# Routing phase of a fused decoder layer: the threshold search written out, identity products on TensorE beside it, and the first expert's gather issued earlier

## The diff under test

In the search, the hardware loop becomes 15 written-out rounds on VectorE and TensorE. The semaphore clears go, and so does the running factor `unit`, whose value is now a constant of each round. TensorE gets extra products of the identity with 512 columns of constants, written to PSUM bank 7 and read by nobody: two after each round's product, two after each of the next two small products, three after the transposes. VectorE now takes expert 0's row numbers right after expert 0's one-hot (TensorE starts on its first half), and waits until GpSimd has issued expert 0's four loads before it goes on to the one-hots of experts 1 to 4. TensorE does the row-number products of expert 1 after the turn of expert 0, and those of expert 2 after expert 0's up products. The row numbers of the first three experts go through banks 5, 6 and 7 (0, 1 and 2 before), so expert 0's down products, which write banks 6 and 7, wait for the third expert's row numbers.

```diff
-    unit = sb("unit", [P, 1])
...
+    oha_half, issued = sem("oha_half"), sem("issued")
...
     def rows_bank(e):
-        return e if e < AHEAD else 0
+        return (5, 6, 7)[e] if e < AHEAD else 0
...
         for e in range(TB):
             gather(e)
+            if e == 0:
+                nc.gpsimd.memset(onesL[:, 0:1], 1.0).then_inc(issued, 1)
...
-        c.link(nc.vector.memset(unit[:], float(1 << (TOP_BIT - 1))))
-        c.clear()
-
-
-        with dve.Fori(0, DIGITS) as i:
-            nxt = dve.snap(i + 1)
+        c.ready()
+        for i in range(DIGITS):
             c.link(TT(cand[:], thr[:].broadcast_to([P, 3]), step[:], ALU.bitwise_or))
             for k in range(3):
                 last = TS(junk[:, k], ES[:], cand[:, k:k + 1].bitcast(F32), None, ALU.is_ge, ALU.add,
                           accum_out=cnt[:, k:k + 1])
             last.then_inc(cnt_ready, 1)
             c.note(TS(step[:], step[:], 2, None, ALU.logical_shift_right))
-            dve.wait_ge(tot_ps, nxt)
+            dve.wait_ge(tot_ps, i + 1)
             c.link(TS(hits[:], ps[:, 1, 0:3], CAP - 0.5, None, ALU.is_ge, ALU.add, accum_out=digit[:]))
-            c.link(TS(digit_at[:], digit[:], unit[:], None, ALU.mult))
-            c.note(TT(thr[:], thr[:], digit_at[:], ALU.bitwise_or))
-            c.note(TS(unit[:], unit[:], 0.25, None, ALU.mult))
-            c.clear()
+            c.link(TS(digit_at[:], digit[:], float(1 << (TOP_BIT - 1 - 2 * i)), None, ALU.mult))
+            c.link(TT(thr[:], thr[:], digit_at[:], ALU.bitwise_or))
...
+                if f == 0 and e == 0:
+                    last.then_inc(oha_half, 1)
             last.then_inc(oha_ready, 1)
...
-        for e in range(AHEAD + 2):
+        one_hot(0)
+        row_numbers(0)
+        dve.wait_ge(issued, 1)
+        for e in range(1, AHEAD + 2):
             one_hot(e)
-            if 1 <= e <= AHEAD:
+            if 2 <= e <= AHEAD:
                 row_numbers(e - 1)
...
+        def full_array(count):
+
+            for _ in range(count):
+                mm(ps[:, 7, :], ident, con[:, 0:512], start=True, stop=True)
+
...
-        with pe.Fori(0, DIGITS) as i:
+        for i in range(DIGITS):
             pe.wait_ge(cnt_ready, i + 1)
             mm(ps[:, 1, 0:3], same_expert, cnt[:], start=True, stop=True).then_inc(tot_ps, 1)
+            full_array(2)
         pe.wait_ge(ties_ready, 1)
         mm(ps[:, 2, 0:1], same_expert, ties[:, 0:1], start=True, stop=True)
         mm(ps[:, 3, 0:1], before, ties[:, 1:2], start=True, stop=True).then_inc(ties_ps, 1)
+        full_array(2)
         pe.wait_ge(seln_ready, 1)
         mm(ps[:, 4, 0:1], before, seln[:], start=True, stop=True).then_inc(off_ps, 1)
+        full_array(2)
...
         last.then_inc(part_ps, 1)
+        full_array(3)
 
         def rows_of(e):
-            pe.wait_ge(oha_ready, e + 1)
+            if e:
+                pe.wait_ge(oha_ready, e + 1)
             if e >= AHEAD:
                 pe.wait_ge(tokT_sb, min(e - AHEAD + 2, E))
             for k in range(TILES):
                 f, s = divmod(k, SEG)
+                if e == 0 and s == 0:
+                    pe.wait_ge((oha_half, oha_ready)[f], 1)
...
         def turn(e):
             pe.wait_ge(gathered[e % TB], 16 * NSLOT * (e // TB + 1))
-            pe.wait_ge(idx_ready, min(max(e - 1, 0) + AHEAD, E))
+            if e > 1:
+                pe.wait_ge(idx_ready, min(e - 1 + AHEAD, E))
...
-        for e in range(AHEAD):
-            rows_of(e)
+        rows_of(0)
         pe.wait_ge(w_in, 16 * len(loads))
         turn(0)
+        rows_of(1)
...
+            if e == 0:
+                rows_of(2)
             if e + 1 < E:
                 turn(e + 1)
+            if e == 0:
+                pe.wait_ge(idx_ready, AHEAD)
```

## The program it belongs to

```python
n_tok = b * s                      # 4096
k = n_tok // E                     # 512 tokens per expert
xf = x.reshape(n_tok, h)           # layer-normed x
Sm = softmax(xf @ Wr + br)
G_t, idx_t = top_k(Sm.T, k)        # per expert
tokens = xf[idx]
mid = silu(einsum('keh,ehf->kef', tokens, Wu) + bu)      # f = 682
out = einsum('kef,efh->keh', mid, W_down) + b_down
y = zeros_like(xf).at[idx].add(G[..., None] * out)
x = x + y
```

## Where the time went without the edit

| what | value |
|---|---|
| median of 3 executions | 1954.16 us (1951.64 to 1961.92) |
| profiled execution, time / span | 1950.57 us / 1948.7 us |
| TensorE, VectorE, ScalarE, GpSimd busy | 81%, 66%, 40%, 10% of the span |
| search rounds, 15 | 1671.6 to 1721.2 us of the span |
| expert 0's four row loads issued; turned on TensorE | from 1743.71; from 1755.22 |
| up and down products of the 8 experts | 1758.4 to 1930.4 |
| granted TensorE clock, 1655 to 1760 us | 0.50 in every stretch read |
| the same, 1760 to 1762 / 1762 to 1764 / 1780 to 1900 | 0.58 / 1.00 / 1.00 |
| TensorE busy, 1680 to 1720 | 7.28 of 40 us |
| DMA share of 16 engines, 1680 to 1700 / 1700 to 1720 | 1.11 / 0.09 (the experts' weights) |

### One profiled run, no edit

One profiled execution on the slowest core, in us unless ns is written; L12 is line 12 of the kernel. 1 busy time (PEld: TensorE's weight loads), 2 busy tenths in 40 slices (PEclk: granted clock), 3 DMA queues, 4 the chain that ended last, 5 costly groups with the idle time before them and its releaser, 6 DMA issues. The chain is left out here.

```text
span 1948.7 us, 49034 instructions
## 1 busy us (share of the span) xinstructions
PE 1582.6 (81%) x20412; PEld 1090.3 (56%) x20412; DVE 1291.3 (66%) x3349; ACT 783.7 (40%) x1706; POOL 203.8 (10%) x205
## 2 busy tenths in 40 slices
PE   4368889898898989888898989898989776219996
PEld 2246566656565656565666656565656453116664
DVE  3666968696969696969686878777877523582311
ACT  2125353545454544444444444444545252002221
POOL 2010101010101010000000000000000000014552
PEclk7569797989898989898988899898989797559998
DMA  4001211112121303030303030303030312702232
GB/s 135 8 5 35 37 47 36 47 36 52 31 58 25 66 17 66 17 67 16 70 13 78 5 81 2 81 2 81 2 76 2 76 32 40 212 9 48 45 52 24
DMA packets 74436, 89.17 MB, mean 46 GB/s; under 512 B 12784, under 2 KB 67600, under 8 KB 70032
## 3 DMA queue, kind: packets, MB, share of 16 engines
q1 hardware_dynamic: 67968, 76.97, 17.8%
q0 software_dynamic: 6144, 8.52, 2.8%
q10 hardware_dynamic: 144, 0.88, 0.1%
HBM read 61.04 MB, written 25.30 MB: 44 GB/s over the span
## 5 line engine op out<-in xcount | busy, mean ns | idle before, releaser
L919 DVE TENSOR_TENSOR tmp<-A,T 128x30 f32<-128x30 f32 (+14 forms) x480 | 162.7, 339 | 14.0
L917 DVE TENSOR_TENSOR T<-T,tmp 128x30 f32<-128x30 f32 (+14 forms) x480 | 162.6, 339 | 13.5
L1310 PE MATMUL psB<-oT,w 128*128 128x256 f32 x512 | 122.0, 388 | 19.0 <-ACT gel L659 18.3
L1020 DVE TENSOR_REDUCE nmax<-psX 128x2 f32<-128x512 f32 x176 | 116.4, 685 | 28.6 <-PE psX L1366 28.1
L1317 PE MATMUL psB<-w,gel 128*128 128x256 f32 x512 | 118.8, 385 | 4.4 <-ACT gel L659 4.4
L931 DVE TENSOR_TENSOR U<-U,psB 32x256 f32<-32x256 f32 x112 | 46.9, 418 | 104.3 <-PE psB L1241 102.9
L1310 PEld LDWEIGHTS psB<-oT,w 128*128 128x128 f32 x512 | 95.2, 193 | 37.2 <-ACT gel L659 24.3
L1317 PEld LDWEIGHTS psB<-w,gel 128*128 128x128 f32 x512 | 94.7, 190 | 24.2 <-ACT gel L659 12.0
L499 POOL TENSOR_TENSOR bg<-gt,gam 128x32 f32<-128x32 f32 x16 | 4.0, 253 | 993.4 <-DVE gam L882 993.4
L1698 DVE TENSOR_TENSOR y<-ps,bdn 128x256 f32<-128x256 f32 x32 | 13.4, 419 | 137.9 <-PE ps L1775 137.9
L1275 PE MATMUL psB<-U,Ke 32*128 32x128 f32 x448 | 89.6, 325 | 12.9 <-DVE U L931 11.6
(11 more groups left out here) (302 smaller groups left out, 3885.1 us busy)
## 6 DMA issues: line engine op xcount, KB each, us to landing
q_stack<-q_scratch SPq DMA_DIRECT2D x128, 128.0 KB, 5.1
k_stack<-k_scratch SPq DMA_DIRECT2D x32, 384.0 KB, 5.2
k_scratch<-k_parts SPq DMA_DIRECT2D x96, 64.0 KB
q_scratch<-q_parts SPq DMA_DIRECT2D x96, 64.0 KB
wdn<-in_L_ffn_W_down SPq DMA_DIRECT2D x8, 640.0 KB
token_table<-hx SPq DMA_DIRECT2D x16, 264.0 KB, 2.2
xt<-in_x SPq DMA_DIRECT2D x16, 256.0 KB, 3.2
k_stack<-k_scratch SPq DMA_DIRECT2D x16, 256.0 KB, 6.2
```

Source lines behind the costliest of these rows:

```text
L917: ca.note(TT(T[:, s + 1:C, 0:m], T[:, s + 1:C, 0:m], t3, ALU.subtract))
L919: ca.note(TT(t3, A[:, s + 1:C, s:s + 1].broadcast_to([P, n, m]), T[:, s:s + 1, 0:m].broadcast_to([P, n, m]), ALU.mult))
L1020: nc.vector.tensor_reduce(nmax[:, half, :, k], ring_bank("s", h).rearrange("p (t s) -> p t s", s=S), AX.X, ALU.min).then_inc(max_ready, 1)
L1310: last = mm(psB[:, part % 2, m * S:(m + 1) * S], w1[:, c, fc * P:(fc + 1) * P], h2T[:, c, :], start=(c == 0), stop=(c == KC - 1))
```

## On the chip

New time over old: 0.9888, so faster.

| | before | changed |
|---|---|---|
| median of executions | 1952.9 us (4, 1944.04 to 1961.92) | 1930.37 us (4, 1925.97 to 1936.04) |
| ratio, 95% interval | 1 | 0.9888 (0.9861 to 0.9916) |
| profiled execution, time / span | 1950.57 / 1948.7 us | 1927.12 / 1925.3 us |
| first instruction of the second phase on TensorE | 1669.9 us | 1663.9 us |
| second phase, from there to the end | 278.8 us | 261.4 us |

What follows compares the result with a forecast made beforehand. A serial chain of small VectorE and TensorE steps, then the first gather, sets the end; -8 + 2.5 - 4 - 1.3 - 4.45 + 0.7 - 4.5 + 2.2 is about -17 us, 1 us given back: 1938 us, range 1931 to 1949.

Steps and rivals of the forecast that it cites:

- code loading: Instruction loading of the search's written-out rounds beside the weight loads: 1 us of the saving given back.
- Loop control: Search: next candidates start about 0.2 us after the threshold's OR, not 0.73 us; over 15 rounds minus 8 us.
- The clock: Search: two rounds bound by TensorE, plus 2.5 us; then halved products, minus 4 us, and small products behind, minus 1.3 us.
- The rival: Search: clock stays at 0.50, every round costs 4.1 us, plus 12 us, about 1959 us; slower given 0.06.
- The gather: Expert 0's gather: two one-hots leave the path, minus 4.45 us; row-number products plus 0.7 us; four issues minus 4.5 us.
- First up products: Up products after the gather: TensorE idles during the gather, so they stay at 10.47 us.
- its 2.2 us: Row-number products of experts 1 and 2 on TensorE's path, and expert 1's gather possibly late: plus 2.2 us.

## Review

### Why the prediction was right on the whole, and which of its terms were off

It forecast 1938 us, 17 us saved less 1 us for code loading; measured were 1930.37 us, 22 us saved, 0.6 us under the low end of the forecast range of 1931 to 1949; the measured ratio of 0.9888, applied to the 1954.16 us that the forecast started from, gives 1932.3 us, just inside it. The direction was right, and the saving within the phase that changed was right to 1.5 us (16 forecast, 17.4 measured). The main cause of the outcome: a serial stretch of some 90 us, in which VectorE, TensorE and GpSimd wait for each other, lost 8.6 us by writing out the rounds (hardware loop, semaphore clear and running factor gone) and, net, 6.2 us by the earlier and undisturbed gather. With each of these parts made alone the second phase took 270.2 and 272.6 us in place of 278.8; with both together it took 264.3 us, and the identity products took it to 261.4 us.

- **Loop control, forecast 8 us: right in size.** The step from a round's OR to the next candidates was read from the trace as 0.73 us, and a plain link as 0.2 us. Written out alone, the rounds fell from 3.32 to 2.75 us and the second phase by 8.6 us; 0.52 us of each round came from the step that was read, 0.05 us from the constant in place of the running factor, which was not in the forecast. Whether the loop itself or its semaphore clear costs more was not tried.
- **The clock, forecast 2.8 us net: right as a sum by luck, its terms wrong in size.** Forecast were two rounds of 4.1 us bound by TensorE (plus 2.5 us), then 0.3 us off each product of counts (minus 4 us), and 1.3 us in the small products behind. Measured: the first round stayed at 2.75 us, since its identity products come behind its own product, and only the second was long (3.66 us, plus 0.9 us). The product fell from 0.59 to 0.39 us, not by half: minus 2.6 us over 13 rounds. The stage behind fell by 1.05 us. These add up to minus 2.75 us because a cost and a gain were both put too high. The same product at twice the clock took two thirds of the time, not half. The Trainium skill, page "TensorE: Matmul & The Clock Gate", Part 1, says that the slow level is the default and that recent activity releases it; the trace agrees, as the search stood at 0.50 with TensorE busy for 7.3 of 40 us and at 1.00 with it busy for 17.3 of 20 us.
- **The rival, a clock that stays at 0.50 and rounds of 4.1 us:** did not happen; the clock read 1.00 through the search.
- **The gather, forecast 8.3 us less 2.2 us given back for row-number products and a late load of expert 1: right.** First one-hot to first issue fell by 3.62 us (3.75 forecast), issue to turn by 4.49 us (4.5 forecast). That VectorE's one-hots stretch the issues, read from 2.96 us beside them and 0.95 us without, held: with the one wait removed the four issues took 2.96, 1.69, 1.89 and 1.89 us in place of 1.17, 0.96, 0.95 and 0.95, and the turn came 4.2 us later. The Trainium skill, page "GPSIMD Engine Reference", section 1. Specifications, says that GpSimd shares its SBUF interfaces with VectorE and contends with instructions of two SBUF inputs; the one-hots are such, and the trace agrees, with 0.95 us against 1.69 to 2.96 us for the same issue.
- **First up products, forecast unchanged at 10.47 us: not so in each profile, but without weight.** They took 11.6 us in one profile of the changed kernel and 10.8 us in another; the clock reached 1.00 some 9 us after the turn of expert 0 began in the one, some 8 us in the other, and 6 to 7 us in the four profiles of the kernel before. The stage from them to the down products took 14.4 and 14.3 us all the same, against 12.5 to 12.9 us before. Where the products were quick, TensorE waited for expert 1's tokens (0.68 us there, 0.72 us in the kernel with the gather part alone). So of the 1.9 us by which this stage grew, 0.9 us are the row-number products of expert 2 and the rest is the late load of expert 1; another 0.3 us went to expert 1's row-number products ahead of it. That is what the forecast had put its 2.2 us down to. That load is late because VectorE takes expert 1's row numbers behind the one-hot of expert 2, at 1736.54 us, though TensorE had them at 1733.3 us; taking them earlier was not tried, nor why the clock rises later.
- **Code loading, forecast 1 us: nothing found.** The forecast had no measurement for this term. Written-out rounds took 2.74 to 2.76 us each while the weights came in at 323 GB/s.
- **Left out of the sum: the first phase.** Its code is the same. It ended at 1663.9 and 1663.3 us in two profiles of the changed kernel, and at 1668.2, 1669.9, 1672.4 and 1676.4 us in four of the kernel before. The kernel before thus scatters over 8 us by itself, and one piece of the same instructions took 97.6 us at a granted clock of 0.87 and 93.3 us at 0.98. A kernel with only the gather part of the change ended the first phase at 1662.8 us, one with all but the identity products at 1671.6 us, one with all but VectorE's wait at 1668.0 us. Scatter of this size can make the 4 to 5 us between 17.4 and 22, and the interval (16 to 27 us) holds 17.4. Two things speak for a real part: both profiles of the changed kernel lie below all four of the other, and without VectorE's wait the whole kernel was 16 to 30 us shorter by its interval, while its second phase was only 14.1 us shorter. No run shows what such a part would be. This stays open: the forecast accounts for 17.4 of the 22 us, and not for the rest.

### What to carry to other kernels

In a serial chain of small instructions count the distance between starts, not the busy time: here 0.57 us of each 3.3 us round went with the hardware loop, its semaphore clear and its running factor, and 15 rounds of it outweighed a doubled TensorE clock three to one. Ahead of indirect loads that a chain waits for, keep large two-input VectorE operations away from GpSimd: an idle VectorE for 5.4 us brought the tokens 4.2 us earlier, of which 3.3 us stayed in the second phase. But look at the next load as well: the one for expert 1 then became what TensorE waited for. Filler products for the clock cost a round when they end after its real product is due (0.9 us here, once), and what they give is bounded by how much of the chain is TensorE time. Compare such a change by the stages whose code it alters, as these repeat within 0.5 us here (278.8 to 279.2 us in four profiles of one kernel), while the whole time scatters by 8 us and more.

### What the runs showed of the hardware that was not expected

- The product of 128x3 float32 took 0.59 us at the clock of 0.50 and 0.39 us at 1.00: a third less, not half.
- The clock was back at 1.00 soon after the start of back-to-back identity products: the first pair of products began at 1667.2 us, and the second at 1670.9 us already ran in 1.96 us, a length of the high level. After the turn of expert 0, at 1729.65 us, with shorter products and gaps between, the first up products were still slow until about 1739 us; in a second profile of the same kernel the turn began at 1729.10 us and they were slow until about 1737 us. The Trainium skill, page "TensorE: Matmul & The Clock Gate", Part 1, says that the point of the rise varies from run to run; the second rounds of 3.66, 3.84, 3.44 and 3.78 us in four profiles with identity products agree.
- One unchanged piece of the first phase took 93.3 us at a granted clock of 0.98, 95.6 us at 0.91 and 97.6 us at 0.87, in different executions.
- The issue of an indirect load of 128 rows took 0.95 to 1.17 us on GpSimd with VectorE idle and 1.69 to 2.96 us beside a VectorE comparison of two inputs in SBUF. The runs show the stretch, not its path.
